# Order of VectorE's, ScalarE's and GpSimd's work in the second pass of an eight-core transformer-like block

**Profiler page.** How to read it: one execution, slowest core, us unless ns; L and a number is a source line. 1 busy time by engine, 2 the same in 40 slices (tenths; PEclk the granted TensorE clock), 3 DMA queues, 4 the chain that set the end, 5 groups by cost and what they waited for, 6 DMA issues and landing times.

```text
span 3319.8 us, 42892 instructions; the slowest of 8 cores (3293.0 to 3319.8 us)
## 1 busy us (share of the span) xinstructions
PE 3110.8 (94%) x14378; PEld 1387.2 (42%) x14378; DVE 1656.2 (50%) x2165; ACT 1101.8 (33%) x1708; POOL 1174.6 (35%) x897
## 2 busy tenths in 40 slices
PE   6898999999999557999999999999999999999997
PEld 2344434444444223444444444444444444444443
DVE  4447999999996121333333333333333345556553
ACT  4444777777776122111111111111111111111111
POOL 0145878777775110110101111111111154444443
PEclk9999999999999778999999999999999999999999
DMA  8963666555553995555546777667777576665563
GB/s 201 261 223 78 143 142 149 134 123 131 129 127 80 134 186 118 112 121 122 121 102 139 160 160 152 147 146 159 152 160 154 139 166 140 140 141 140 141 137 105
DMA packets 672585, 474.18 MB, mean 143 GB/s; under 512 B 584154, under 2 KB 584410, under 8 KB 672368
## 3 DMA queue, kind: packets, MB, share of 16 engines
q1 hardware_dynamic: 605168, 246.18, 38.3%
q0 software_dynamic: 67200, 225.26, 25.4%
HBM read 234.66 MB, written 109.05 MB: 104 GB/s over the span
## 4 chain that ended last, share of the span: by engine, by line
PE 79%; DVE 9%; issue 5%; SPq 3%; DMA 3%; ACT 1%; DVEq 0%; POOL 0%; ACTq 0%; POOLq 0%
PE PS L589 27%; PE PV L604 27%; PE EP L304 7%; PE PY L497 6%; SPq L1362 3%; PE G L340 2%; PE Mq L573 2%; DVE dl L796 2%; DVE g L762 2%; DVE x L770 2%; PE PF L304 2%; PE PZ L304 2%; DMA xqT<-sc_xn 1%; DMA xr<-x 1%; DVE bst L638 1%
## 5 line engine op out<-in xcount | busy, mean ns | idle before, releaser
L589 PE MATMUL PS<-KT,qT 128*128 128x512 bf16 x4096 | 908.3, 380 | 8.9 <-ACT P L1102 8.9
L604 PE MATMUL PV<-V,PT 128*128 128x512 bf16 x4096 | 904.9, 379 | 0.0
L589 PEld LDWEIGHTS PS<-KT,qT 128*128 128x128 bf16 x4096 | 401.8, 98 | 494.9 <-issue 14.3
L604 PEld LDWEIGHTS PV<-V,PT 128*128 128x128 bf16 x4096 | 400.5, 98 | 483.5
L853 DVE TENSOR_REDUCE mxs<-PS 128x1 f32<-128x1024 f32 x256 | 313.5, 1225 | 534.1 <-PE PS L589 534.1
L1252 POOL DMA_DIRECT2D sc_z<-zs x96 | 51.7, 539 | 1178.0 <-PE PS L589 1092.8
L1102 ACT ACTIVATE P<-PS,nb 128x2048 bf16<-128x2048 f32 x128 | 249.9, 1953 | 371.8 <-DVE nb L866 371.6
L1097 ACT ACTIVATE al<-nb,nb 128x1 f32<-128x1 f32 x96 | 28.3, 295 | 894.7 <-DVE nb L869 894.7
L304 PE MATMUL PZ<-W_dd,xnT 128*128 128x512 bf16 x1024 | 233.1, 381 | 5.6 <-DVE Cs L786 5.6
L497 PE MATMUL PY<-WrT,xnT 128*128 128x512 bf16 x1024 | 233.1, 381 | 0.0
L304 PE MATMUL PF<-W_eff,xn2T 128*128 128x512 bf16 x1024 | 231.5, 379 | 0.0
(11 more groups left out here) (163 smaller groups left out, 3373.4 us busy)
## 6 DMA issues: line engine op xcount, KB each, us to landing
xr<-x SPq DMA_DIRECT2D x128, 512.0 KB, 4.6
sc_z<-zs POOLq DMA_DIRECT2D x96, 512.0 KB, 5.3
zl<-sc_z POOLq DMA_DIRECT2D x96, 512.0 KB, 6.0
qT<-sc_qT POOLq DMA_DIRECT2D x128, 256.0 KB, 5.2
sc_x<-x SPq DMA_DIRECT2D x64, 256.0 KB, 3.2
sc_xn<-xn3b SPq DMA_DIRECT2D x64, 256.0 KB, 4.7
V<-sc_xn POOLq DMA_DIRECT2D x64, 256.0 KB, 10.0
x2l<-sc_x POOLq DMA_DIRECT2D x32, 512.0 KB, 5.5
```

The costliest lines, as they stand in the source:

```text
L589: ins = t.matmul(PS[:, b * 512:(b + 1) * 512], qT[m % 3][:, c, :], KT[r % 2][:, c, b * 512:(b + 1) * 512], start=(c == 0), stop=(c == 7))
L604: ins = t.matmul(PV[:, h * 512:(h + 1) * 512], PT[n % 2][:, j, :], V[r % 2][:, j, h * 512:(h + 1) * 512], start=(j == 0), stop=(j == 15))
```

**Starting point.**

- time, median of 3 runs: 3318.08 us (3311.86 to 3483.39)
- profiled execution: 3321.58 us, span of the slowest core 3319.8 us
- busy over the span: PE 94%, DVE 50%, ACT 33%, POOL 35%
- second pass, 600 to 750 us (150 us): PE 140.18, DVE 141.20, ACT 116.41, POOL 116.09 us busy; granted clock 1.00
- one step of the second pass: 12.25 us (u1b starts at 711.64 and at 723.90 us)
- GpSimd's four operations of one step start at: 711.40, 715.10, 717.42, 719.91 us; the last ends at 722.27 us
- matmuls of one step: 52 (PZ 16, PY 16 + 2, PF 16, sums 2)

**Reference program.**

```python
def attn_a(x):                      # x = LN(x)
    delta, Bs, Cs, residual = split(x @ W_proj.T, 4)
    delta = softplus(delta @ W_delta.T + b_delta)
    dA = exp(delta * A1) * B1
    dB = cumsum(delta * B1, axis=1)
    uC = sum(x * Cs, axis=1); Csum = sum(Cs, axis=1)
    return dA * uC + dB * Csum + residual * D
def ffn(x):  return x @ (W + up_aux @ (lora_up @ (lora_down @ down_aux))).T + b
def attn_b(x): q, k, v = x@Wq.T+bq, x@Wk.T+bk, x@Wv.T+bv; return softmax(q @ k.T / 32) @ v

x = x + attn_a(LN(x))
x = x + ffn(LN(x))
x = x + attn_b(LN(x))
x = x + ffn(LN(x))
return x
```

**Patch.** Three orders are turned. VectorE: the two 128x1 operations of the third layernorm (mean3) stood right behind x2_add; now they stand behind running, which writes u1b. GpSimd: its wait for u1b stood before its second operation (x1_bias); now it stands before the first (decay_in). ScalarE: rstd3 is split; its square (square3) comes first, then normal1 (the first layernorm's normalisation of a later tile, which stood behind decay), then the rest of rstd3, normal3 and decay. No operation is added or removed.

```diff
--- before.py
+++ after.py
@@ -746,6 +746,9 @@
             v.scalar_tensor_tensor(x2[i % 2][:, :], PF[:, :], 1.0, x1b[i % 2][:, :], ALU.mult, ALU.add,
                                    accum_out=m[:, 0:1]).then_inc(x2_v, 1)
 
+        def mean3(i):
+
+            m = mv3[i % 2]
             v.wait_ge(x2_v, i + 1)
             v.scalar_tensor_tensor(m[:, 4:5], m[:, 0:1], -1.0 / 1048576.0, m[:, 0:1], ALU.mult,
                                    ALU.mult).then_inc(m3_v, 1)
@@ -813,6 +816,9 @@
                 carry(n + 2)
             if 0 <= n + 3 < NT:
                 running(n + 3)
+            if n >= 1:
+                mean3(n - 1)
+            if 0 <= n + 3 < NT:
                 scaled(n + 3)
             if 0 <= n + 2 < NT:
                 x1_add(n + 2)
@@ -1031,13 +1037,16 @@
             s.activation(xn2b[:, :], x1[i % 2][:, :], AF.Identity, bias=m[:, 4:5],
                          scale=m[:, 2:3]).then_inc(xn2_s, 1)
 
-        def rstd3(i):
+        def square3(i):
             m = mv3[i % 2]
             s.wait_ge(x2_v, i + 1)
             if i >= 1:
                 s.wait_ge(q3_s, i)
             s.activation(sq3[:, :], x2[i % 2][:, :], AF.Square, accum_out=m[:, 1:2]).then_inc(q3_s, 1)
             s.activation(m[:, 3:4], m[:, 0:1], AF.Identity, scale=-1.0 / 1024.0).then_inc(n3_s, 1)
+
+        def rstd3(i):
+            m = mv3[i % 2]
             s.wait_ge(q3_s, i + 1)
             s.wait_ge(e3_v, i + 1)
             s.activation(m[:, 2:3], m[:, 1:2], AF.Ln, bias=m[:, 4:5], scale=1.0 / 1024.0).then_inc(r3a_s, 1)
@@ -1062,12 +1071,14 @@
 
         for n in range(-6, NT + 1):
             if n >= 1:
+                square3(n - 1)
+            if n + 6 < NT:
+                normal1(n + 6)
+            if n >= 1:
                 rstd3(n - 1)
                 normal3(n - 1)
             if 0 <= n + 3 < NT:
                 decay(n + 3)
-            if n + 6 < NT:
-                normal1(n + 6)
             if 0 <= n + 2 < NT:
                 normal2(n + 2)
             if 0 <= n + 4 < NT:
@@ -1185,10 +1196,9 @@
                 if n == -3:
                     g.wait_ge(uc_mm, 1)
                     g.wait_ge(row_ld, 80)
+                g.wait_ge(u1_v, n + 4)
                 decay_in(n + 3)
             if 0 <= n + 1 < NT:
-                if n + 3 < NT:
-                    g.wait_ge(u1_v, n + 4)
                 x1_bias(n + 1)
             if n + 3 < NT:
                 decay_out(n + 3)
```

**Effect.** New time over old: 0.9836, so faster.

The changed kernel takes 3262.86 us (median of 4 runs, 3256.49 to 3269.98). The ratio to the kernel before is 0.9836, with a 95% interval of 0.9819 to 0.9854: some 54 us less (3318 us x 0.0164). The profiled execution has a span of 3268.2 us on its slowest core, against 3319.8 us.

The account below looks back on a forecast made before the run. The prediction took VectorE to pace the second pass at 12.25 us a step, and TensorE after the change at 11.3 to 11.5 us: 0.8 us less over about 60 steps, 3318 - 48 = 3270 us, range 3255 to 3300.

Parts of the forecast that it names:

- the first step of the argument: Second pass: VectorE, busy 94% of a 12.25 us step, sets the pace, its time inflated by u1b and the 128x1 multiply beside GpSimd.
- about the same moment: u1b takes 3.19 us where GpSimd's first product already runs, and ends about when that has ended; 1.22 us with GpSimd idle.
- VectorE would fall to about 9.5 us of work a step: Second pass: VectorE loses 1.95 us (u1b) and 0.9 us (small multiply) of a step, falling to about 9.5 us.
- the small add behind the multiply: VectorE's add after the third layernorm's multiply: took 0.15 us although GpSimd had started before it, so it isn't held.
- the multiply would slip in: The third layernorm's 128x1 multiply runs behind u1b and ahead of GpSimd's four operations, no longer taking 1.06 us.
- The forecast's route to a slower kernel: Multiply misses its slot, stands 2.1 us behind GpSimd's first product; ScalarE's exponential late, GpSimd's loop 12.5 us: 3335 us.
- GpSimd's loop, now serial with u1b: GpSimd's four operations 9.5 us, plus u1b 1.2 us, plus two hand-overs of 0.15 to 0.3 us: 11.2 us a step.
- GpSimd's issues of weight transfers: The DMA issues of the weights in the second pass were said to fall beside u1b; no size given.
- ScalarE could take the later small add: ScalarE waits later for the add but does its square and first normalisation meanwhile; its exponential still precedes GpSimd's third operation.
- TensorE's need: TensorE's work in the second pass needs about 11.4 us a step and then sets the pace, at 11.3 to 11.5 us.
- 60 steps: Second pass: 0.8 us less over about 60 steps, some 48 us; nothing behind the pass changes.
- The forecast's ceiling: No more than TensorE's wait (0.87 us a step) can be won, about 1.6%, save for a somewhat denser matmul stream.

**Why the prediction was right.**

The main cause of the outcome: before, two VectorE instructions with two SBUF inputs were held by GpSimd operations, u1b (the sum of the running sum and x) for about 2 us and a 128x1 multiply for about 0.9 us a step, which made VectorE the pacing engine at 12.25 us a step. The change takes both holds away, and TensorE, whose work needs 11.22 us, sets the pace. With u1b given one SBUF input and one in PSUM (x left out of the sum) and no order changed, both holds were gone, the step was 11.22 us and the ratio 0.9822 (0.9771 to 0.9873); the whole change has 11.22 us and 0.9836.

- That VectorE's time was inflated by GpSimd, and not real work, was the first step of the argument, and it holds. u1b started at 711.64 us beside a GpSimd operation that ended at 713.75 us, and ended itself at 714.83 us. The forecast called this about the same moment; it is 1.08 us later, so most of u1b's own 1.22 us came behind GpSimd's operation. With one input in SBUF and one in PSUM it takes 1.22 us beside GpSimd. By the Trainium skill (SBUF — State Buffer, Who interferes with whom), a VectorE instruction with two SBUF inputs contends with a GpSimd instruction that reads SBUF; the port pair that they share is an exclusive lock, and issue order, not the form of the operation, decides who is blocked. The traces agree in both directions (u1b 3.19 us behind GpSimd; GpSimd's operation 2.96 us behind u1b).
- That VectorE would fall to about 9.5 us of work a step: right, 11.22 us less the 1.80 us that it waits for TensorE is 9.4 us.
- That the small add behind the multiply, with one SBUF input, is not held: right. It took 0.15 us in every kernel, also where GpSimd had started 0.16 us before it.
- That the multiply would slip in between u1b and GpSimd's first operation: right, 0.15 us at 705.52 us, against GpSimd's start at 705.87 us. The forecast's route to a slower kernel was that it would miss this slot. With GpSimd's early wait taken back it does miss it and takes 2.31 us, ScalarE's exponential comes late, and GpSimd waits 1.51 us a step for it; the step is then 12.24 us and the kernel no faster than before (ratio 0.9992). So the late exponential does cost a step its gain; no run shows the forecast's 12.5 us, for the missed slot together with the early wait.
- That GpSimd's loop, now serial with u1b, would need 11.2 us and stay below TensorE's: right, with little to spare. The four operations take 9.5 us from first start to last end, u1b 1.2 us, and the hand-overs 0.21 and 0.26 us. GpSimd's fourth operation ends at 704.17 us and u1b starts at 704.38 us, of which 0.17 us is the wait for the running sum. By these figures, as an estimate, GpSimd and VectorE together have 0.2 us a step left at most. GpSimd's issues of weight transfers (0.58 us each) fall into its wait for u1b, as forecast: the steps that hold them took 11.22 us too, but for the one of 12.84 us with VectorE's additional work and its neighbour of 11.35 us.
- That ScalarE could take the later small add: right; even in its old order TensorE was busy 150.00 of 150 us, with one execution of 3273.7 us. The kernel with u1b's second input in PSUM, and the one with the multiply's in PSUM and GpSimd's wait moved, had that old order too, and steps of 11.22 us.
- The size was a little too small: 48 us was forecast, some 54 us measured. The term that was off is TensorE's need, which was taken as about 11.4 us (12.25 less its wait of 0.87 us). In an unbroken stream it is 11.22 us: the two matmuls of the sums' product take 0.43 us in the chain where they took 0.59 us behind a wait, and the rest of the stream runs at 3.45 us for 16. So a bound step gained 1.03 us and not 0.8. The other term, 60 steps, erred the other way: 63 intervals took 54.7 us less, 0.87 us each on average, since nine steps of the kernel before had already taken 11.2 to 11.5 us, at the start of the pass, at its end and three between. That the two errors partly cancel is luck: 60 steps of 1.03 us would be 62 us. The forecast's ceiling of about 1.6%, no more than TensorE's wait, is close to the 1.64% measured.

What the forecast did not say, and the runs show, is how the parts hang together. Moving GpSimd's wait alone makes the kernel slower (ratio 1.0082, step 12.62 us), although u1b is then at 1.22 us: the multiply, ahead of the running sum, is held for 2.32 us of GpSimd's fourth operation, and GpSimd then waits 3.12 us for u1b. Moving VectorE's and ScalarE's work without GpSimd's wait brings nothing (0.9992). VectorE's and GpSimd's parts together give the gain, and ScalarE's part isn't needed for it. VectorE's part by itself was not run.

**What to carry to other kernels.**

Where GpSimd works in SBUF all the time, look at every VectorE instruction with two SBUF inputs, the 128x1 ones too, and at casts inside SBUF: compare its mean with its shortest time, and its end with the end of the GpSimd operation beside it. Such an instruction is either kept apart from GpSimd's work or given an input in PSUM; here freeing one 128x1 multiply alone gave a ratio of 0.9881 (in a test kernel with a false variance; the right value would have to be in PSUM first, and what that costs was not measured). When it is kept apart, the two engines become one serial loop, so nothing that can be held may stand between GpSimd's last operation and the instruction that lets GpSimd start again: the same early wait made the kernel 0.8% slower with the multiply ahead of u1b, and 1.6% faster with it behind.

**What the runs showed of the hardware.**

- Whoever starts second is held, to about the end of the first: a multiply of 128x1, 0.15 us alone, took 2.32 us when it started 0.05 us behind a GpSimd operation of 2.36 us, and a GpSimd operation of 2.36 us took 3.23 us when it started 0.21 us behind u1b.
- One SBUF input doesn't free every VectorE instruction. A 128x8 cast to bf16 inside SBUF, once a pass, took 0.17 us where it started in a gap of GpSimd (the kernel before, at 411.47 us), and 1.73 us in the changed kernel, to the end of the GpSimd operation that had started 0.66 us before it:

```profile
405.75 2.36 POOL L1187 TENSOR_TENSOR ea<-ea,R 128x1024 f32<-128x1024 f32 x1
...
406.41 1.73 DVE L803 CAST bqh<-cf_sb 128x8 bf16<-128x8 f32 x1
```

- A VectorE addition of an SBUF and a PSUM operand (1.22 us) wasn't slowed by GpSimd's operation beside it, nor was GpSimd's (2.36 us) by it.
- TensorE at a granted clock of 1.00 took an unbroken stream of 52 matmuls of 512 columns in 11.22 us, 0.216 us each.
